# One of eight state products moved to ScalarE and TensorE in a Mamba scan, with a shorter softplus and a folded group norm

### What does this kernel compute?

```python
xn = (xf - mu) * rsqrt(var + 1e-05) * ln_w + ln_b          # over the 128 channels
xin, z = split(xn @ W_in.T)
u = silu(causal_conv(xin) + conv_b)                        # 256 channels
dt, Bm, Cm = split(u @ W_xproj.T)
delta = softplus(dt @ W_dt.T + b_dt)
def step(h, xs):                                           # h: 256 channels x 16 states
    dA = exp(d_t[..., None] * A)
    h = dA * h + (d_t * u_t)[..., None] * B_t[:, None, :]
    y = einsum('bdn,bn->bd', h, C_t)
y = (ys + u * D) * silu(z)
return y @ W_out.T
```

### What was edited?

Unit 3 of every tile gets its product with C in another way. TensorE transposes the states of 128 pixels into `c_ps`, in four blocks, ScalarE multiplies them by C as a per-partition scale and writes them back to the chain buffer, and 16 TensorE products with the identity turn them back and sum them in `y_ps`. GpSimd keeps the product of units 2 and 6, and of unit 1 in every second tile; VectorE has units 0, 4, 5, 7 and unit 1 in the other tiles. The broadcast of C for unit 4 comes at the end of its step. Softplus is computed as Exp and Ln, where the bias comes in through a row of ones in the product, and VectorE takes the maximum of it and the linear value. Group norm's scale of the first layer is multiplied into the centring matrix, and its shift becomes a bias of the Square and a term of the product on VectorE.

```diff
@@ -37,8 +37,11 @@
 UNITS = HALVES * GROUPS
 NUNITS = UNITS * TILES
 X_BUFS, DA_BANKS, ZS_BUFS, U_BUFS = 5, 3, 3, 2
-B_ROW, C_ROW = 32, 48
+B_ROW, C_ROW, ONE_ROW = 32, 48, 96
+LINEAR_FROM = 20.0
 TAPS = 9
+TURNED, BLOCKS = 3, T // C
+TURN_AT = {(0, 0): 0, (0, 1): 1, (0, 3): 2, (1, 1): 3}
 
 
...
@@ -60,8 +63,8 @@
 AT = {
     "norm_in": -12, "variance": -11, "xn": -10, "xc1": -10, "xc0": -9, "silu": -8,
     "xdbl": -7, "dt": -6, "delta": -5, "du": -4, "rep0": -4, "rep1": -2,
-    "b0": -4, "b1": -3, "b2": -2, "b3": -2, "c1": -2, "c3": 1,
-    "skip0": -1, "skip1": 3, "gate0": 6, "gate1": 10, "project": 12, "stats": 15,
+    "b0": -4, "b1": -3, "b2": -2, "b3": -2, "c1": -1, "c2": 0,
+    "turn": -2, "skip0": -1, "skip1": 3, "gate0": 6, "gate1": 10, "project": 12, "stats": 15,
 }
 FIRST, LAST = min(AT.values()), NUNITS - UNITS + max(AT.values())
...
@@ -83,10 +86,17 @@
 
 def on_pool(q):
 
-    return q % UNITS in (1, 3, 5)
+    t, k = divmod(q, UNITS)
+    return k in (2, 6) or (k == 1 and t % 2 == 1)
+
+
+def on_act(q):
+
+    return q % UNITS == TURNED
 
 
 POOLED = [sum(on_pool(j) for j in range(n)) for n in range(NUNITS + 1)]
+VECTORED = [sum(not on_pool(j) and not on_act(j) for j in range(n)) for n in range(NUNITS + 1)]
 
 
...
@@ -96,7 +106,12 @@
 
 def vectored(n):
 
-    return n - POOLED[n]
+    return VECTORED[n]
+
+
+def c_spread(g, n):
+
+    return sum(on_pool(UNITS * t + g) or on_pool(UNITS * t + GROUPS + g) for t in range(n))
 
 
...
@@ -447,6 +465,8 @@
                 pe.wait_ge(S["dts_ready"], t + 1)
                 if vectored(q):
                     pe.wait_ge(S["prod_ready"], vectored(q))
+                if k == TURNED + 1:
+                    pe.wait_ge(S["tprod_ready"], BLOCKS * (t + 1))
                 mm(c_ps[:, :], c_sel[:, k % GROUPS, :], dts[t % 2]).then_inc(S["cbc_ready"], 1)
 
...
@@ -469,8 +489,43 @@
                 m.then_inc(S["sums_done"], 1)
 
 
+            def turn_rates(t):
+                pe.wait_ge(S["dts_ready"], t + 1)
+                pe.wait_ge(S["lnv_ready"], min(t + 2, TILES))
+                if t >= 2:
+                    pe.wait_ge(S["x0_upd"], t - 1)
+                for b in range(BLOCKS):
+                    m = mm(mid_ps[1][:, STATES * b:STATES * (b + 1)], dts[t % 2][:, C * b:C * (b + 1)],
+                           ident[:, C_ROW + TURNED:C_ROW + DS:STATES])
+                m.then_inc(S["ct_ps"], 1)
+
+
+            def turn_block(q, b):
+                t = q // UNITS
+                if b == 0:
+                    pe.wait_ge(S["scan_ready"], QUADS * (q + 1))
+                    pe.wait_ge(S["prod_ready"], vectored(q))
+                else:
+                    pe.wait_ge(S["tprod_ready"], BLOCKS * t + b)
+                for d in range(QUADS):
+                    m = pe.transpose(c_ps[:, C * d:C * (d + 1)], chain[q % X_BUFS][:, d, C * b:C * (b + 1)], ident)
+                m.then_inc(S["ht_ready"], 1)
+
+
+            def turned_sums(q, b):
+                t, h = q // UNITS, q % UNITS // GROUPS
+                pe.wait_ge(S["tprod_ready"], BLOCKS * t + b + 1)
+                for s in range(STATES):
+                    m = mm(y_ps[h][:, C * b:C * (b + 1)], chain[q % X_BUFS][:, s, C * b:C * (b + 1)], ident,
+                           start=False, stop=(b == BLOCKS - 1 and s == STATES - 1))
+                if b == BLOCKS - 1:
+                    m.then_inc(S["sums_done"], 1)
+
+
             def convolved(t, h):
                 pe.wait_ge(S["xn_ready"], t + 1)
+                if t and h == 1:
+                    pe.wait_ge(S["ct_ready"], t)
                 for k in range(D_CONV):
                     m = mm(mid_ps[h][:, :], w_c[:, k, C * h:C * (h + 1)], xn[:, k:k + T],
                            start=(k == 0), stop=(k == D_CONV - 1))
@@ -482,30 +537,49 @@
                     for n, h in enumerate((1, 0)):
                         pe.wait_ge(S["u_ready"], HALVES * t + n + 1)
                         mm(mid_ps[h][:, :], w_z[:, C * h:C * (h + 1)], xn[:, D_CONV - 1:]).then_inc(S["z_ready"], 1)
+                t = tile_at(w, "turn")
+                if t is not None:
+                    turn_rates(t)
                 q = unit(w)
-                if q is not None and not on_pool(q):
+                if q is not None and on_act(q):
+                    turn_block(q, 0)
+                if q is not None and not on_pool(q) and not on_act(q) and q % UNITS != TURNED + 1:
                     bcast_c(q)
+                q = unit(w - 1)
+                if q is not None and on_act(q):
+                    turn_block(q, 3)
+                q = unit(w - 2)
+                if q is not None and on_act(q):
+                    turned_sums(q, 3)
                 for q in (w - 2, w - 1):
-                    if unit(q) is not None and due(q) == w:
+                    if unit(q) is not None and not on_act(q) and due(q) == w:
                         sums(q)
                 for h in range(HALVES):
                     t = tile_at(w, f"skip{h}")
                     if t is not None:
                         skip(t, h)
+                q = unit(w)
+                if q is not None and on_act(q):
+                    turn_block(q, 1)
+                    turn_block(q, 2)
+                q = unit(w - 1)
+                if q is not None and on_act(q):
+                    for b in range(BLOCKS - 1):
+                        turned_sums(q, b)
                 t = tile_at(w, "project")
                 if t is not None:
                     pe.wait_ge(S["gate_done"], HALVES * (t + 1))
                     pe.wait_ge(S["delta_ready"], min(t + 3, TILES))
+                    pe.wait_ge(S["ct_ready"], min(t + 2, TILES))
                     mm(mid_ps[1][:, :], ident, px(t), stop=False)
                     for h in range(HALVES):
                         m = mm(mid_ps[1][:, :], w_out[:, h, :], zs[t % ZS_BUFS][:, h, :], start=False, stop=(h == 1))
                     m.then_inc(S["proj_ready"], 1)
                 t = tile_at(w, "norm_in")
                 if t is not None:
-                    pe.wait_ge(S["g_ready"], t + 1)
                     if t:
                         pe.wait_ge(S["delta_ready"], t)
-                    mm(mid_ps[0][:, :], center, g_tile).then_inc(S["cen_ready"], 1)
+                    mm(mid_ps[0][:, :], center, px(t)).then_inc(S["cen_ready"], 1)
                 t = tile_at(w, "variance")
                 if t is not None:
...
@@ -529,6 +603,10 @@
                     for h in range(HALVES):
                         mm(mid_ps[h][:, :], w_dt[:, h, :], dts[t % 2]).then_inc(S["dt_ready"], 1)
 
+                q = unit(w)
+                if q is not None and q % UNITS == TURNED + 1:
+                    bcast_c(q)
+
             pe.wait_ge(S["kernels_in"], KERNELS_IN)
             group_norm(1)
...
@@ -732,6 +810,17 @@
                     act.wait_ge(S["scan_ready"], i - DA_BANKS + 1)
                 act.activation(da_ps[i % DA_BANKS][:, :], delta_rep[h][:, d, :], ACT.Exp,
                                scale=a_neg[:, QUADS * k + d:QUADS * k + d + 1]).then_inc(S["da_ready"], 1)
+
+
+            def turned_product(q, b):
+                t = q // UNITS
+                act.wait_ge(S["ht_ready"], BLOCKS * t + b + 1)
+                act.wait_ge(S["ct_ready"], t + 1)
+                turned = c_ps[:, :].rearrange("p (m s) -> p s m", s=STATES)
+                for s in range(STATES):
+                    a = act.activation(chain[q % X_BUFS][:, s, C * b:C * (b + 1)], turned[:, s, :], ACT.Copy,
+                                       scale=c_turned[:, b, s:s + 1])
+                a.then_inc(S["tprod_ready"], 1)
 
 
             def gates(t):
@@ -758,17 +847,14 @@
 
             def after_decay(w, n):
                 t = tile_at(w, "norm_in")
-                if t is not None and n == 0:
-                    act.wait_ge(S["gshift_ready"], 1)
-                    if t:
-                        act.wait_ge(S["xn_ready"], t)
-                        act.wait_ge(S["z_ready"], HALVES * t)
-                        act.activation(xn[:, 0:D_CONV - 1], xn[:, T:T + D_CONV - 1], ACT.Copy).then_inc(S["hist_done"], 1)
-                        act.wait_ge(S["hist_done"], t)
-                    act.activation(g_tile, px(t), ACT.Identity, scale=grstd, bias=gshift).then_inc(S["g_ready"], 1)
+                if t is not None and n == 0 and t:
+                    act.wait_ge(S["xn_ready"], t)
+                    act.wait_ge(S["z_ready"], HALVES * t)
+                    act.activation(xn[:, 0:D_CONV - 1], xn[:, T:T + D_CONV - 1], ACT.Copy).then_inc(S["hist_done"], 1)
                 if t is not None and n == 3:
+                    act.wait_ge(S["cenb_ready"], 1)
                     act.wait_ge(S["cen_ready"], t + 1)
-                    act.activation(sq, mid_ps[0][:, :], ACT.Square).then_inc(S["sq_ready"], 1)
+                    act.activation(sq, mid_ps[0][:, :], ACT.Square, bias=cen_bias).then_inc(S["sq_ready"], 1)
```

(80 more changed lines are left out.)

### Where does the old version spend its time?

The page is one execution under the profiler, slowest core; times in us unless marked ns, Lnnn a source line. Parts: engine busy times, 40 slices in busy tenths (PEclk is TensorE's granted clock), DMA queues, the critical chain, the costliest instruction groups (busy, mean ns, idle before and its releaser), DMA issues.

```text
span 2497.8 us, 23899 instructions; the slowest of 8 cores (2491.3 to 2497.8 us)
## 1 busy us (share of the span) xinstructions
PE 1813.9 (73%) x6962; PEld 819.0 (33%) x6962; DVE 2264.6 (91%) x2298; ACT 1399.1 (56%) x2307; POOL 2112.0 (85%) x684
## 2 busy tenths in 40 slices
PE   1676677666677666676766677766488998788888
PEld 0222222222222222222222222222144554787577
DVE  3499999999999999999999999999969999899578
ACT  0566666766666666667666667666422221543522
POOL 1499999999999999999999999999948998665056
PEclk9788888888888888888888888888689999899789
DMA  5566666566666566666566666566410000000101
GB/s 158 93 106 119 104 117 111 93 102 121 104 112 117 93 99 121 107 111 117 95 97 119 109 108 121 96 97 115 74 48 1 0 1 0 1 1 1 35 22 47
DMA packets 123251, 205.75 MB, mean 82 GB/s; under 512 B 23792, under 2 KB 28912, under 8 KB 121968
## 3 DMA queue, kind: packets, MB, share of 16 engines
q1 hardware_dynamic: 120288, 202.72, 47.5%
q10 hardware_dynamic: 2832, 1.49, 0.3%
HBM read 13.29 MB, written 4.19 MB: 7 GB/s over the span
## 4 chain that ended last, share of the span: by engine, by line
POOL 37%; issue 16%; PE 15%; DVE 15%; DMA 7%; ACT 6%; SPq 3%; ACTq 1%; POOLq 0%; DVEq 0%
POOL arena L1006 18%; PE bank L425 15%; POOL arena L1016 7%; DMA arena<-arena 6%; POOL over L1025 5%; DVE v_part L1307 3%; SPq L366 3%; POOL arena L997 3%; DVE arena L1178 3%; POOL over L1028 3%; DVE arena L1170 2%; ACT bank L733 2%; POOL over L1031 1%; DVE arena L1317 1%; ACT L738 1%
## 5 line engine op out<-in xcount | busy, mean ns | idle before, releaser
L1170 DVE TENSOR_TENSOR_SCAN arena<-bank,state,arena 128x512 f32<-128x512 f32 x1024 | 1225.8, 1263 | 57.8 <-issue 46.2
L1006 POOL TENSOR_TENSOR arena<-arena 128x2048 f32<-128x2048 f32 x256 | 1154.1, 4542 | 10.2 <-DMA arena<-arena 10.2
L733 ACT ACTIVATE bank<-arena,a_neg 128x512 f32<-128x512 f32 x1024 | 702.6, 690 | 542.1 <-DVE arena L1170 536.9
L425 PE MATMUL bank<-arena,w_c 128*128 128x512 f32 x704 | 405.3, 712 | 157.4 <-DVE arena L1186 155.5
L425 PE MATMUL bank<-arena,sum_sel 128*32 128x512 f32 x2048 | 315.1, 704 | 252.0 <-DVE arena L1178 248.9
L1016 POOL TENSOR_TENSOR arena<-arena 128x2048 f32<-128x2048 f32 x96 | 434.0, 4521 | 65.8 <-ACT state L722 65.8
L1178 DVE TENSOR_TENSOR arena<-arena,bank 128x2048 f32<-128x2048 f32 x160 | 362.8, 2268 | 15.7 <-PE bank L425 15.5
L425 PEld LDWEIGHTS bank<-arena,w_c 128*128 128x128 f32 x704 | 159.0, 232 | 362.7 <-DVE arena L1186 187.5
L425 PE MATMUL bank<-v_part,w_hl 128*128 128x256 f32 x1728 | 229.1, 293 | 36.3 <-DVE v_part L1307 33.8
L425 PEld LDWEIGHTS bank<-v_part,w_hl 128*128 128x128 f32 x1728 | 219.5, 199 | 52.1 <-DVE v_part L1307 41.8
L425 PE MATMUL bank<-arena,c_sel 128*128 128x512 f32 x320 | 188.7, 675 | 20.6 <-DVE arena L1178 20.6
(11 more groups left out here) (148 smaller groups left out, 2368.8 us busy)
## 6 DMA issues: line engine op xcount, KB each, us to landing
arena<-arena SPq DMA_DIRECT2D x512, 256.0 KB, 4.6
arena<-arena SPq DMA_DIRECT2D x768, 64.0 KB, 3.9
xres<-in_x SPq DMA_DIRECT2D x8, 1024.0 KB, 11.6
out<-arena SPq DMA_DIRECT2D x16, 256.0 KB, 2.0
arena<-over SPq DMA_DIRECT2D x32, 64.0 KB
arena<-in_w SPq DMA_DIRECT2D x2, 576.0 KB, 5.7
arena<-in_t_rot SPq DMA_DIRECT2D x1, 1024.0 KB, 7.4
arena<-in_conv_rows ACTq DMA_DIRECT2D x1, 512.0 KB
```

Of the source, the lines that this page charges most:

```text
L425: return pe.matmul(dst, lhs, rhs, start=start, stop=stop)
L733: act.activation(da_ps[i % DA_BANKS][:, :], delta_rep[h][:, d, :], ACT.Exp, scale=a_neg[:, QUADS * k + d:QUADS * k + d + 1]).then_inc(S["d ...
L1006: pool.tensor_tensor(chain[q % X_BUFS], du_rep[h], b_sb[g].unsqueeze(1).broadcast_to([C, QUADS, T]), ALU.mult).then_inc(S["drive_ready"], 1)
L1170: dve.tensor_tensor_scan(x, da_ps[i % DA_BANKS][:, :], x, state[:, QUADS * k + d:QUADS * k + d + 1], ALU.mult, ALU.add).then_inc(S["scan_r ...
```

### How long did it take before?

| | before |
|---|---|
| device time, median of 3 | 2500.69 us (2499.51 to 2547.6) |
| profiled execution: its time, and its span | 2499.57 us, 2497.8 us |
| busy over the span: PE, DVE, ACT, POOL | 1813.9, 2264.6, 1399.1, 2112.0 us |
| busy in the stretch 800 to 1200 us: PE, DVE, ACT, POOL | 278.73, 387.13, 275.39, 383.80 us of 400 |
| granted TensorE clock in that stretch | 0.87 |
| product with C on POOL / on DVE, mean of one | 4.52 us / 2.27 us |

### What was predicted before the run?

DVE (387 of 400 us) and POOL (384) were taken to bind the Mamba block together at 53.6 us a tile. 53.6 - 1.1 + 6.6, less 1.7, gives 57.4 us; 32 tiles add about 125 us: 2625 us, range 2485 to 2685.

### Did it help?

The edit cost 10.1% of the run time.

The changed kernel is slower: 2798.24 us (median of four, 2740.84 to 2827.89) against 2506.88 us, a ratio of 1.1007 with an interval of 1.0839 to 1.1175. In some runs of every kernel the cores of one die, or two cores of it, show a lower granted clock and take longer, so runs with a die near 0.75 are left out of the ratio, and where a kernel has no run without such cores, cores at its usual clock are compared. 2740.84 us is the run in which all eight cores had 0.855 or 0.856, and experiments are compared with it. Numbers of the trace are taken from the profiled run (2772.36 us). Its slowest core, shown here, has a span of 2770.6 us at a clock of 0.82, and its cores 0 to 3 have 2732.3 to 2737.6 us at 0.855. From 400 to 1600 us these cores do not differ: core 0 too has 629 scans there, and 160.9 us of waits ahead of products where core 5 has 160.4.

A forecast was written before the change was run, and what follows sets the result against it.

The forecast's parts named there:

- VectorE's wait ahead of unit 4's product with C: Mamba block, unit 4's step: DVE reaches the product after 4.8 us, PE's broadcast ends at 11.4 us, adding 6.6 us a tile.
- The relief: Mamba block: POOL loses 2.3 us and DVE 1.1 us of product work a tile; alone this gives 36 us.
- ScalarE's small activations: Unit 3 in the Mamba block: 16 small activations, about equal to those saved on ACT, lie off the path.
- less the idle time that DVE has now, 1.7 us a tile: Mamba block: DVE's present idle time, 13 of 400 us, is subtracted from the tile's time, 1.7 us a tile.
- The other side: Unit 4's broadcast comes while DVE waits anyway, PE running ahead; only relief remains, about 2455 us; faster by over 2%: 0.18.

### Why was the prediction right about the cause and short in the size?

Forecast were 2625 us and a range of 2485 to 2685 us, slower. The direction and the cause held; the time lies above the range.

**Main cause.** The turned unit (unit 3, whose product goes by way of TensorE and ScalarE), with the new split of the other products between GpSimd and VectorE, made the kernel 240 us slower (2740.84 against 2500.69 us), and over half of that is TensorE's order. TensorE takes its products in order, and the turned unit put 12 products and 4 transposes, with the projection and the centring product, ahead of the broadcast of C on which VectorE waits. VectorE's wait ahead of its products rose from 0.3 to 8.2 us a tile. With that one broadcast moved ahead of projection and centring, and nothing else, the kernel took 2633.06 us instead of 2740.84: 108 us back. Ordering the step in full, broadcast, projection, centring, then turned sums, gave 129 us of the 240 back (2605.8 against 2734.8 us, medians of cores 0 to 3, at granted clocks of 0.894 and 0.855). With the turned unit taken out altogether and GpSimd's products back at units 1, 3 and 5, softplus and norm left as changed, it was 2504.33 us, as before. On the order the Trainium skill, page "PSUM — Partial Sum Buffer", section "Engine vs sequencer instructions", says that TensorE starts and completes matmuls in program order; the trace agrees, with 11.3 us of them ahead of and including a broadcast that could have begun 7.9 us sooner.

**VectorE's wait ahead of unit 4's product with C: right in mechanism, somewhat too small.** The prediction added up PE's step from single costs: 9.5 us from the transposes to the end of the broadcast, so 6.6 us of standing still. Measured are 11.3 us (985.42 to 996.71) and, over the 19 steps of the stretch from 400 to 1600 us, 7.2 us. The pieces that were longer are those at TensorE's half clock, below.

**The relief: right in size.** The work on VectorE was to fall by 1.1 us a tile; it fell from 51.8 to 50.7 us. It brings nothing, since an engine that waits isn't the one to relieve. That ScalarE's small activations would be off the path holds only in part: from 980.10 to 986.53 us the chain that ended last runs through them, ScalarE's decays and TensorE's transposes in turn.

**The step that failed: "less the idle time that DVE has now, 1.7 us a tile".** The prediction took away the idle time of the kernel before and kept only one new wait, which gave 57.4 us. The real tile has 61.1 us. That idle time did not go, it grew: beside the wait for unit 4, 7.0 us a tile over the stretch, VectorE waits 1.2 us a tile ahead of another product (0.3 before) and 2.2 us ahead of scans (1.5 before). The product's broadcast comes late in TensorE's order. The scans wait for GpSimd's drives: each of the 20 waits ended 0.08 or 0.09 us after a drive, 1.3 us in one step and 2.95 us in another of every second tile. A late TensorE also frees the chain buffers late, so that GpSimd stood still 226.3 us in 1200 us for TensorE's sums. But the 2.95 us were the same in all four other kernels with the turned unit (three other orders, and one without twelve of the sums), while that standing still fell to between 199.1 and 142.5 us, so how much of the scans' wait is TensorE's lateness, and how much the new split of GpSimd's products, is not shown. So the sum was 0.4 us short on the wait that it had (7.0 against 6.6) and 3.4 us on those that it hadn't; less 0.1 us of work that is 3.7 us a tile, 118 us in 32 tiles.

**The other side.** That PE might run ahead of VectorE, for 2455 us, did not occur in any of the 19 steps: PE waits for ScalarE's third block before it begins, and all its work of the step comes after.

**What stays open.** No order of the same work came within 100 us of before. The fullest reordering left 6.2 us of waits a tile against 1.8, and leaving out three quarters of the turned sums still left 5.5, and one core took 2575.9 us where the same core took 2496.0 before. What of this is the transposes, what the four round trips between TensorE and ScalarE, what the half clock, and what the new split of products between GpSimd and VectorE, was not taken apart.

### What carries over to other kernels?

Work moved to an engine with idle time is free only if it stands behind everything that others await from that engine in the same step; average idle share (TensorE 70% busy here) says nothing on that. Ahead of such a move, write down the engine's order for the step, add the durations up to each result that another engine needs, and compare with the time when it is needed; then do the same for the engines that wait next, as a second broadcast and GpSimd's drives made 3.4 us a tile of waits beside the 7.0 that were easy to see. Where a profile names the engine that ended a wait, compare the times: 12.8 us of the scans' waits stood under ScalarE, whose decay had been ready 0.4 to 0.6 us when GpSimd's drive ended. When one awaited result is moved forward, look at who awaits the one that it passed: the broadcast put ahead of the turned sums, the projection and the centring product gave 59 us, and put behind the turned sums 108.

### What did the runs show of the hardware?

TensorE came into the step of unit 4 at half its clock: in all 19 of these steps from 400 to 1600 us the granted clock is 0.50 over the 2.8 us that begin 11.2 us ahead of VectorE's product. The stretches of one such step of the changed kernel (us of the span, busy times with counts, then granted clock, DMA share and GB/s):

```profile
985.40:986.40 1.00, 0.98 (x4) 0.71 (x4) 1.00 (x2) 1.00 (x4) 1.00 (x1) 0.50 0.90 318
986.40:988.30 1.90, 1.90 (x9) 0.20 (x8) 1.71 (x2) 1.90 (x6) 1.57 (x1) 0.50 0.83 174
988.30:992.30 4.00, 4.00 (x29) 3.97 (x26) 0.00 (x0) 0.09 (x1) 3.70 (x1) 0.69 0.90 228
992.30:996.80 4.50, 4.41 (x12) 1.67 (x10) 0.05 (x1) 1.77 (x4) 0.81 (x1) 1.00 0.89 89
```

The granted clock is 0.50 (1.2 GHz) in the transposes and the sums, 0.69 on average in the turned sums, and 1.00 (2.4 GHz) from the projection on. Ahead of it PE had waited 2.53, 1.24 and 1.60 us for ScalarE, with bursts of 0.66 us between that still ran at 1.00. The level is not new, as the kernel before has 0.50 from 1037.60 to 1039.50 us, but here it lies on the waited path. The sums of a unit take 1.94 us here and 1.06 us at full clock (1001.10 us of the same trace), the twelve turned products 4.09 us against 2.84 us in the kernel with these products put last, where they come at 1.00, and the four transposes 1.11 against 0.66 us. Together that is 2.6 us of the 11.3, an estimate from these rows. The Trainium skill, page "TensorE: Matmul & The Clock Gate", Part 1, describes the throttled state as the default, from which activity releases the array; the trace agrees, in that the clock rose only after PE had been busy without a pause from 985.42 us on.

A transpose of 128 x 128 in float32 is one instruction and a product with the identity of the same size two: the trace counts 4 for the four transposes of a block, and 24 for twelve products. In ScalarE's group the 128 x 128 product has a mean of 370 ns, but four in a row take 1.12 to 1.18 us, as they overlap; a sum of means would give 1.48 us.
